# A decoder on eight cores: the expert selector fetched by GpSimd instead of rounded by ScalarE

### What does this kernel compute?

```python
x = x + _L0_ffn_ref(_layernorm(x, axis=-1), ...)   # 3rd of 12 sublayers
...
x = x + _L3_ffn_ref(_layernorm(x, axis=-1), ...)   # 12th of 12

def _L3_ffn_ref(x, gate_w, w1, w2, shared_w1, shared_w2):
    H, I, E, TOP_K = (256, 176, 16, 6)             # L0: 8 experts, 2 picked
    ...
    shared_out = _silu_and_mul(xf @ shared_w1.T) @ shared_w2.T
    probs = jax.nn.softmax((xf @ gate_w.T).astype(jnp.float32), axis=-1)   # L0: sigmoid
    routing_weights, selected = jax.lax.top_k(probs, TOP_K)
    combine = jnp.zeros((T, E)).at[jnp.arange(T)[:, None], selected].add(routing_weights)
    gate_up = jnp.einsum('th,eoh->teo', xf, w1)
    act = _silu_and_mul(gate_up)
    moe_out = jnp.einsum('te,tei,ehi->th', combine, act, w2)
    return (moe_out + shared_out).reshape(B, S, Hd)
```

### Which lines change?

GpSimd starts each of the two sublayers by issuing a DMA that brings `select` from DRAM straight into its rounded tile, in the fp32r type, with a semaphore of its own. ScalarE no longer copies it: it rounds the first two chunks, then the features, then the third chunk ahead of the router's scores; the loop then starts to round with the fourth. The selector leaves L0's weights (6088 KB with it) and the separate load ahead of L3's experts is gone.

```diff
-SEMS = 125
+SEMS = 122
@@ class Core
+        self.select_loaded = {name: own(f"select_loaded_{name}") for name in ("L0f", "L3f")}
@@ experts
-    select_loaded = w["select"] if "select" in w else core.weights("L3sel")["select"]
...
-    wh_done, wl_done, select_done = sem("wh_done"), sem("wl_done"), sem("select_done")
+    wh_done, wl_done, select_done = sem("wh_done"), sem("wl_done"), core.select_loaded[name]
@@ gpsimd
+        nc.gpsimd.dma_start(select, exact(core.dram[f"select_{name}"])).then_inc(select_done, 16)
         n_gpsimd(pool)
         pool.wait_ge(s["xn_done"], B)
@@ tensor
-                pe.wait_ge(select_done, 1)
+                pe.wait_ge(select_done, 16)
@@ scalar
         split(0)
-        if "select" not in w:
-            act.wait_ge(core.weights_loaded["L3sel"], 16)
-        nc.scalar.activation(select, select_loaded, ACT.Copy).then_inc(select_done, 1)
+        split(1)
         if kind == "sigmoid":
             nc.scalar.preload_act_table_set(SIGMOID_SET)
         n_scalar(act)
-        split(1)
+        split(2)
         score_scalar(act)
         nc.scalar.preload_act_table_set(SILU_SET)
         for step in range(chunks + 1):
...
-            if step + 2 < chunks:
+            if step >= 1 and step + 2 < chunks:
                 split(step + 2)
@@ loads
-         "L3x": ["L3sel"], "L3f": []}
+         "L3x": [], "L3f": []}
@@ packing
+    out["select_L0f"], out["select_L3f"] = twice(selector(8, 11 * P, 176)), twice(selector(16, 22 * P, 176))
-    out["w_L3sel"] = pack("L3sel", {"select": twice(selector(16, 22 * P, 176))})
```

More of the change, by code:

```diff
@@ L163 @@
 WEIGHT_BASE = {"L0a": 9000, "L0x": 34476, "L0f": 22300, "L1a": 9000, "L1x": 24500, "L1f": 17250, "L2a": 3600,
-               "L2f": 33690, "L3a": 36270, "L3f": 4600, "L3sel": 24000}
+               "L2f": 33690, "L3a": 36270, "L3f": 4600}
 EXACT_SIZE = 12352
@@ L2710 @@
 WEIGHT_PARTS = {"L0a": [], "L0x": [], "L0f": [], "L1a": [], "L1x": [], "L1f": [], "L2a": [], "L2f": [],
-                "L2x": [], "L3a": [], "L3x": [], "L3f": [], "L3sel": []}
+                "L2x": [], "L3a": [], "L3x": [], "L3f": []}
 def constants(slope):
@@ L2842, in arrays_of @@
                           down(i["L0_ffn_exp_wd"], i["L0_ffn_shared_wd"])),
-        "select": twice(selector(8, 11 * P, 176))})
+        })
+    out["select_L0f"], out["select_L3f"] = twice(selector(8, 11 * P, 176)), twice(selector(16, 22 * P, 176))
     w1, s1 = i["L3_ffn_w1"], i["L3_ffn_shared_w1"]
```

### What did one profiled run look like?

How to read it: one execution, slowest core, us unless ns; L and a number is a source line. 1 busy time by engine, 2 the same in 40 slices (tenths; PEclk the granted TensorE clock), 3 DMA queues, 4 the chain that set the end, 5 groups by cost and what they waited for, 6 DMA issues and landing times. The chain is left out here.

```text
span 612.5 us, 10485 instructions; the slowest of 8 cores (599.1 to 612.5 us)
## 1 busy us (share of the span) xinstructions
PE 543.9 (89%) x3684; PEld 449.0 (73%) x3684; DVE 383.2 (63%) x1035; ACT 325.7 (53%) x718; POOL 262.6 (43%) x238
## 2 busy tenths in 40 slices
PE   5999987797799799999899989897899968889997
PEld 5999974454699699983568978744566657669997
DVE  3677856998455556677844434488987155455554
ACT  6877744998565455534556655202244232256663
POOL 2655632010385444405977544132442121137883
PEclk9999997999899899999999999987788867778999
DMA  8990019100470740006000019220000089110000
GB/s 233 327 305 3 2 38 328 65 2 1 159 264 2 263 158 2 1 1 241 2 1 1 2 58 341 87 89 1 1 0 1 0 285 357 54 48 1 2 2 18
DMA packets 4355, 57.32 MB, mean 94 GB/s; under 512 B 592, under 2 KB 976, under 8 KB 2128
## 3 DMA queue, kind: packets, MB, share of 16 engines
q1 hardware_dynamic: 4304, 56.66, 27.3%
HBM read 56.40 MB, written 0.26 MB: 93 GB/s over the span
## 5 line engine op out<-in xcount | busy, mean ns | idle before, releaser
L1089 POOL TENSOR_TENSOR exact_parts<-arena,exact_parts 128x768 fp32r<-128x768 f32 x39 | 72.0, 1849 | 19.6 <-PE bank L1147 14.2
L224 POOL TENSOR_TENSOR arena<-arena 128x1 f32<-128x1 f32 x24 | 12.8, 551 | 102.2 <-DVE arena L204 102.2
L1108 PE MATMUL bank<-exact_parts 128*128 128x256 f32 x156 | 42.2, 291 | 0.0
L1109 PE MATMUL bank<-exact_parts 128*128 128x256 f32 x156 | 41.8, 289 | 0.0
L1169 ACT ACTIVATE exact_parts<-arena 128x768 fp32r<-128x768 f32 x39 | 32.7, 839 | 8.5 <-DVE x_tokens L896 5.7
L181 PE MATMUL bank<-const_sb 128*128 128x128 f32 x152 | 27.5, 354 | 10.7 <-DMA const_sb<-in_const 4.3
L181 PEld LDWEIGHTS bank<-const_sb 128*128 128x128 f32 x152 | 25.3, 260 | 14.2 <-DMA const_sb<-in_const 4.3
L1114 PE MATMUL bank<-exact_parts 128*128 128x256 f32 x156 | 32.4, 293 | 1.1 <-POOL exact_parts L1089 1.1
L847 ACT ACTIVATE arena<-arena 128x256 f32<-128x256 f32 x64 | 29.1, 504 | 4.8 <-DVE arena L911 4.8
L1108 PEld LDWEIGHTS bank<-exact_parts 128*128 128x128 f32 x156 | 31.2, 200 | 0.0
L1109 PEld LDWEIGHTS bank<-exact_parts 128*128 128x128 f32 x156 | 31.1, 199 | 0.0
(11 more groups left out here) (404 smaller groups left out, 1839.8 us busy)
## 6 DMA issues: line engine op xcount, KB each, us to landing
arena<-in_w_L3f SPq DMA_DIRECT2D x1, 9616.0 KB, 33.5
arena<-in_w_L0a SPq DMA_DIRECT2D x7, 1280.0 KB, 21.1
arena<-in_w_L2a SPq DMA_DIRECT2D x1, 6800.0 KB, 24.4
arena<-in_w_L1a SPq DMA_DIRECT2D x1, 6280.0 KB, 22.5
arena<-in_w_L1x SPq DMA_DIRECT2D x1, 6272.0 KB, 21.9
arena<-in_w_L0f SPq DMA_DIRECT2D x1, 6088.0 KB, 22.6
arena<-in_w_L1f SPq DMA_DIRECT2D x1, 3608.0 KB, 13.8
arena<-in_w_L3sel SPq DMA_DIRECT2D x1, 1408.0 KB, 6.3
```

Source lines behind the costliest of these rows:

```text
L1089: nc.gpsimd.tensor_tensor(exact(wl[:, i % LOW_SLOTS, :]), chunk_w[:, c, :], wh[:, i % SLOTS, :], ALU.subtract).then_inc(wl_done, 1)
L1108: nc.tensor.matmul(banks[n], high[:, n * KD + k, :], xh[:, k, :], start=(k == 0), stop=False)
L1109: nc.tensor.matmul(banks[n], high[:, n * KD + k, :], xl[:, k, :], start=False, stop=False)
```

### How fast was the old version?

| | us |
|---|---|
| median of 3 runs (614.91, 617.98, 649.24) | 617.98 |
| profiled execution | 614.26 |
| span of its slowest core (core 7), granted clock 0.922 | 612.5 |
| spans of the other cores | 599.1 to 609.4 |
| busy PE, DVE, ACT, POOL in that span | 543.9, 383.2, 325.7, 262.6 |
| L0's experts start / L3's experts start | 159.7 / 543.2 |

### Did it help?

Slower: a run takes 1.6% more time than it did.

| | before | after |
|---|---|---|
| median, us | 618.50 (4 runs, 614.91 to 649.24) | 629.72 (4 runs, 623.09 to 647.23) |
| ratio after to before | | 1.0163, 95% interval 1.0091 to 1.0235 |
| profiled execution, us | 614.26 | 627.43 |
| span of the slowest core, us | 612.5 (core 7) | 625.7 (core 0) |

By the ratio the kernel became about 10 us slower (6 to 14 by its interval). The medians and the ratio differ a little because the ratio leaves out executions in which the cores of one die had a lower clock.

The account below looks back on a forecast made before the run. TensorE was taken to set the pace in both expert sublayers once chunks roll, so only their starts could change. Gains of 1.7 us less 0.6 us for GpSimd's issues gave about -1.1 us of 618: 616.5 us predicted, range 611 to 623.

Parts of the forecast that it names:

- the selector is first used about 14 us into each sublayer, so its landing should be hidden: In L0's and L3's experts: the selector's DMA lands before its first use about 14 us in, so it adds no time.
- The strongest way to the slow side: L0's experts: selector served behind the 6280 KB load, landing past 182; TensorE stands some 10 us, kernel about 628; no own chance.
- the sum: Whole kernel: -1.7 us of gains plus 0.6 us for GpSimd's issues, about -1.1 us of 618, or 0.2%.
- GpSimd's issue: Start of both sublayers: issuing the DMA before LayerNorm's power takes one to two us, likely 0.3 us late each, 0.6 in all.
- 1.1 us were forecast for L0: L0's experts: with three chunks rounded ahead, nearly all of TensorE's 1.1 us wait for GpSimd's third low part returns.
- 0.6 us for L3: L3's experts: about 0.4 us back from the features and 0.2 us of TensorE's wait for a low part.
- the 0.4 forecast for them: L3's experts: transposes ended about 0.4 us before the selector's copy and the first features' rounding, so about 0.4 us come back.
- The 0.2 us forecast for TensorE's wait for a low part: L3's experts: 0.2 us of TensorE's wait for a low part comes back.

### Why was the prediction wrong?

The prediction was 616.5 us, range 611 to 623, with 4% for slower by over 2%; the kernel took 629.72 us, 1.6% above the kernel before.

**The step that failed: "the selector is first used about 14 us into each sublayer, so its landing should be hidden".** That holds in L3, where the 1408 KB take 6.6 us with no other transfer. In L0 the 704 KB were issued 0.3 us after the 6280 KB load of the next sublayer's weights and took 25.2 us, while the first matmul that uses them was ready 13 us in. TensorE stood 12.4 us, all engines behind it, and the granted clock after the wait was lower: 22 matmuls in the 4 us after it instead of about 35, some 1.5 us more. L0's experts went from 41.6 to between 53.5 and 55.0 us. This wait for the selector's transfer is the main cause of the outcome. With the load held back until the selector had landed, everything else unchanged, the transfer took 5.1 us, the wait was gone and the sublayer took 40.6 to 41.3 us. With the change made in L0 alone the wait was 9.5 to 11.9 us; with it made in L3 alone the sublayer took 41.6 to 41.9 us again on the cores whose clock stayed up.

**The strongest way to the slow side was close to what happened, and it was given too little weight.** It said that the selector might be served behind the load, land past 182 us and cost some 10 us, for 628 us in all. Landing, cost and time came out close (185.8, 12.4 and 629.7). The nearness of the numbers is in part luck, as its mechanism was not quite that. The DMA engines did not serve the load first: from 165 to 180 us they moved 83 packets of the load and 80 of the selector, one for one, with 50 KB and 5.6 KB in each. Each transfer had 144 packets in all, so equal turns with unequal packets made the small one as long as the large one. With the load cut into eight DMAs, so that its packets were 6.3 KB, both still in flight together, the selector landed in 8.4 to 12.9 us and the wait was at most 0.2 us. Of the arbitration the Trainium skill, "DMA: Bandwidth & Descriptors", section "Queues, rings and completion order", says that each DMA engine round-robins between the queues it has work for, a packet at a time. The traces agree once both queues move packets: 83 to 80, and 50 to 47 with the small packets.

**What could have been read beforehand.** The load's 22.5 us for 6280 KB was known from the trace of the kernel before, and the diff puts the selector's issue at the same wait of the sublayer, on another queue. Two transfers of 6984 KB together need about 25 us at the load's rate. Landing in time needed the small one to go first or to get about half of the bytes, and nothing in the trace promised that; in the kernel before one queue did all loads, so no row showed how two share. Yet the late landing was left out of the sum, and out of the range too: the range ended at 623, below the 628 worked out for it, and it had no chance of its own (the 4% were for slower by over 2%, while 628 is 1.6% above the kernel before). "Should be hidden" was an assumption, not a reading.

**GpSimd's issue: over-sized, and off the path.** It was put at 1 to 2 us, with about 0.3 us late in each sublayer. It took 0.74 and 0.64 us. LayerNorm's power on GpSimd, which comes behind the issue, still began 1.1 us after each sublayer's start, as before: 0.1 us after the issue had ended in L0, and 0.2 us after it in L3, where it waited for VectorE's result. It cost nothing.

**The gains: right in kind, near in size for L0, too small for L3.** 1.1 us were forecast for L0 and 0.6 us for L3. GpSimd made its first three low parts in one piece of 5.37 us and TensorE's wait of 1.1 us for the third was gone; where the selector's wait was removed, the sublayer was 0.9 us shorter than before. In L3 the features were rounded 0.47 us earlier, near the 0.4 forecast for them. The 0.2 us forecast for TensorE's wait for a low part were read on core 7, whose clock there was 0.81 and lower. On the cores with the full clock TensorE waited 1.2 us for that low part, 0.5 us for the features and 0.3 us for a high part; with the change made in L3 alone 0.2 us of these three waits were left, and the sublayer took 66.4 to 66.5 us instead of 68.0 to 68.1. That is a gain of 1.6 us.

**The sum, put together.** On the slowest cores of the two profiles: L0's experts +13.4 us, L1's attention -1.1, L2's experts +1.7, L3's experts -1.5, and the rest about +0.7; 625.7 - 612.5 = 13.2. L1's attention starts with the clock at 0.56 in its first 2 us before and at 1.00 after; the first row is core 7 before, the second core 0 after:

```profile
201.30:203.30 2.00, 2.00 (x13) 0.56 0.77 251
```

```profile
215.30:217.30 2.00, 2.00 (x20) 1.00 0.24 75
```

That gives back about 1 us. L1's attention took 73.4 or 73.5 us on four of the eight cores after and on six where the load was held back and no wait preceded it; before, and where only L3 was changed, no core was below 74.3. So it goes with the new start of L0's experts, but what in it moves the clock's dip stays open. The -1.5 us of L3's experts is of the size of the gain above, though two cores of unlike clock are compared here (69.3 and 67.8 us; the eight cores took 68.0 to 69.6 before and 67.8 to 69.3 after). The change touches nothing in L2's experts; their +1.7 us differs from core to core with the clock (16.3 to 18.2 before, 17.9 to 19.9 after).

**What stays open.** The whole-kernel times of the experiments scatter by more than the effect wherever cores have a clock of 0.88 or less. With the change in L0 alone and the load held back, the two executions that the ratio uses were 2% above the kernel before, and both had such cores; set beside executions of the kernel before that had such cores too, it took the same (626.95 to 632.06 against 628.27 to 631.41 us). Whether the change has any hand in which cores lose clock was not settled. Open too is why the selector's first packet moved some 5 us after its issue beside the load, and 2 us after it without. Holding back the load cost nothing visible here; how such a version compares with the kernel before in a run of like clocks was not measured closely enough for a gain of 2 us.

### What carries over to other kernels?

Before a small transfer is moved to another queue, look at what is in flight at that moment: its own length in an empty stretch (6.6 us for 1408 KB) says nothing about its length beside a bulk load. Where two queues take turns by packets, count the packets and not the bytes: here 128 rows of 5.6 KB lasted as long as 128 rows of 50 KB beside them. Issue the urgent transfer first and wait for it, or cut the bulk load so that its packets are no larger. If a rival way to the slow side rests only on how a shared resource is divided, and no row shows the division, its time belongs inside the range. And read the waits of a stage on more than the slowest core: the one with the lowest clock hides waits that the others have (0.2 us against 1.2 here).

### What did the runs show of the hardware?

- SyncE's and GpSimd's DMA queues shared the 16 DMA engines packet by packet, with packets of like and of unlike size: 83 to 80 packets with 4.17 to 0.45 MB, and 50 to 47 with 0.28 to 0.26 MB.
- A packet of 50 KB kept its engine for 2.4 us, one of 5.6 KB for 0.33 us.
- GpSimd's transfer started later beside a load in flight, whatever the load's packet size: no selector packet moved before 166 us with the issue at 160.64 (50 KB packets), none before 164 with the issue at 159.3 (6.3 KB packets), and the first between 162 and 163 with the issue at 160.41 and nothing else in flight.
- A DMA issued by GpSimd held GpSimd for 0.64 us (1408 KB) and 0.74 us (704 KB), not for longer with more bytes.
